# Loading the weights of eight subjects in two halves, ordering columns in the picks, and matmuls on zeros at the start

## The edit

The load of all weights into `weight_halves` is replaced by two loads straight into `weight_bank`: subjects 0 to 3 into the low partitions (SyncE's queue), 4 to 7 into the high ones (ScalarE's queue). ScalarE copies the first four to the high partitions in one operation, VectorE the other four to the low ones. The columns are put in their order by the picks, which read every second element, and both halves now have even columns first, so that the quarter that GpSimd sums is row 0 of the high half instead of row 1. TensorE multiplies zeros five times before its loop.

```diff
--- before.py
+++ after.py
@@ -8,6 +8,7 @@
 SLOTS = 8
 PICK_AHEAD = 4
 PRODUCTS = 2
+WARM_UP = 5
 
 
 def subject_residual_kernel(nc, x, subjects, weights, out):
@@ -27,18 +28,20 @@
     TILES = B // 2
     LAPS = TILES // SLOTS
     BANKS = T // PSUM_BANK_COLS
+    FIRST, SECOND = slice(0, S // 2), slice(S // 2, S)
     LOW, HIGH = slice(0, H), slice(H, C)
     add = mybir.AluOpType.add
 
     x_of_tile = x.rearrange("(n a) (h r) t -> n (a h) (r t)", a=2, r=R)
     out_of_tile = out.rearrange("(n a) (h r) t -> n (a h) (r t)", a=2, r=R)
 
+    weights_of_row = weights.rearrange("s (h r) d -> h s (r d)", r=R)
+
     with ExitStack() as ctx:
         x_ring = ctx.enter_context(nc.sbuf_tensor("x_ring", [C, SLOTS, R, T], f32))
 
-        weight_halves = ctx.enter_context(nc.sbuf_tensor("weight_halves", [C, S // 2, R, D], f32))
+        weight_bank = ctx.enter_context(nc.sbuf_tensor("weight_bank", [C, S, R, D], f32))
 
-        weight_bank = ctx.enter_context(nc.sbuf_tensor("weight_bank", [C, S, R, D], f32))
         weight_ring = ctx.enter_context(nc.sbuf_tensor("weight_ring", [C, SLOTS, R, D], f32))
         crossed = ctx.enter_context(nc.sbuf_tensor("crossed", [C, 2, T], f32))
         subject_row = ctx.enter_context(nc.sbuf_tensor("subject_row", [1, B], i32))
@@ -46,7 +49,9 @@
                    for i in range(PRODUCTS)]
 
         subjects_in = ctx.enter_context(nc.semaphore("subjects_in"))
-        weights_in = ctx.enter_context(nc.semaphore("weights_in"))
+        low_in = ctx.enter_context(nc.semaphore("low_in"))
+        high_in = ctx.enter_context(nc.semaphore("high_in"))
+        zeroed = ctx.enter_context(nc.semaphore("zeroed"))
         bank_low = ctx.enter_context(nc.semaphore("bank_low"))
         bank_high = ctx.enter_context(nc.semaphore("bank_high"))
         x_in = [ctx.enter_context(nc.semaphore(f"x_in{s}")) for s in range(SLOTS)]
@@ -65,8 +70,7 @@
 
         @block.sync
         def _(sp):
-            sp.dma_start(weight_halves[:, :, :, :],
-                         weights.rearrange("(i a) (h r) d -> (a h) i (r d)", a=2, r=R)).then_inc(weights_in, DMA_INC)
+            sp.dma_start(weight_bank[LOW, FIRST, :, :], weights_of_row[:, FIRST, :]).then_inc(low_in, DMA_INC)
             for t in range(TILES):
                 slot, lap = t % SLOTS, t // SLOTS
                 if lap:
@@ -76,32 +80,24 @@
         @block.vector
         def _(dve):
             dve.sem_inc(summed, PRODUCTS)
-            dve.wait_ge(weights_in, DMA_INC)
-            for i in range(S // 2):
-                for place, parity in ((0, 0), (1, 1)):
-                    cols = slice(place * H, (place + 1) * H)
-                    dve.tensor_copy(weight_bank[LOW, 2 * i, :, cols], weight_halves[LOW, i, :, parity::2])
-                    last = dve.tensor_copy(weight_bank[LOW, 2 * i + 1, :, cols], weight_halves[HIGH, i, :, parity::2])
-            last.then_inc(bank_low, 1)
+            dve.memset(crossed[:, 0, 0:PSUM_BANK_COLS], 0.0).then_inc(zeroed, 1)
+            dve.wait_ge(high_in, DMA_INC)
+            dve.tensor_copy(weight_bank[LOW, SECOND, :, :], weight_bank[HIGH, SECOND, :, :]).then_inc(bank_low, 1)
             with dve.Fori(0, LAPS) as lap:
                 for slot in range(SLOTS):
                     low, high = product[slot % PRODUCTS]
                     dve.wait_ge(multiplied, lap * SLOTS + (slot + 1))
                     dve.tensor_tensor(x_ring[LOW, slot, 0, :], low[LOW, :], x_ring[LOW, slot, 0, :], add)
-                    dve.tensor_tensor(x_ring[HIGH, slot, 0, :], high[HIGH, :], x_ring[HIGH, slot, 0, :], add)
+                    dve.tensor_tensor(x_ring[HIGH, slot, 1, :], high[HIGH, :], x_ring[HIGH, slot, 1, :], add)
                     dve.tensor_tensor(x_ring[LOW, slot, 1, :], low[HIGH, :], x_ring[LOW, slot, 1, :], add).then_inc(summed, 1)
 
         @block.scalar
         def _(act):
+            act.dma_start(weight_bank[HIGH, SECOND, :, :], weights_of_row[:, SECOND, :]).then_inc(high_in, DMA_INC)
             act.dma_start(subject_row[0:1, :], subjects.rearrange("(one b) -> one b", one=1)).then_inc(subjects_in, DMA_INC)
             act.sem_inc(copied, PRODUCTS)
-            act.wait_ge(weights_in, DMA_INC)
-            for i in range(S // 2):
-                for place, parity in ((0, 1), (1, 0)):
-                    cols = slice(place * H, (place + 1) * H)
-                    act.copy(weight_bank[HIGH, 2 * i, :, cols], weight_halves[LOW, i, :, parity::2])
-                    last = act.copy(weight_bank[HIGH, 2 * i + 1, :, cols], weight_halves[HIGH, i, :, parity::2])
-            last.then_inc(bank_high, 1)
+            act.wait_ge(low_in, DMA_INC)
+            act.copy(weight_bank[HIGH, FIRST, :, :], weight_bank[LOW, FIRST, :, :]).then_inc(bank_high, 1)
             for t in range(TILES + 1):
                 if t < TILES:
                     high = product[t % PRODUCTS][1]
@@ -123,16 +119,20 @@
 
                 for a, half in enumerate((LOW, HIGH)):
                     subject = pool.value_load(subject_row[0:1, bass.ds(tile * 2 + a, 1)], min_val=0, max_val=S - 1)
-                    done = pool.tensor_copy(weight_ring[half, slot, :, :], weight_bank[half, bass.ds(subject, 1), :, :])
+                    done = pool.tensor_copy(
+                        weight_ring[half, slot, :, :].rearrange("h r (q k) -> h r q k", q=2),
+                        weight_bank[half, bass.ds(subject, 1), :, :].rearrange("h s r (k q) -> h (s r) q k", q=2))
                 done.then_inc(picked, 1)
 
             def join(tile, slot):
 
                 pool.wait_ge(copied, tile + (PRODUCTS + 1))
-                pool.tensor_tensor(x_ring[HIGH, slot, 1, :], crossed[HIGH, slot % 2, :], x_ring[HIGH, slot, 1, :],
+                pool.tensor_tensor(x_ring[HIGH, slot, 0, :], crossed[HIGH, slot % 2, :], x_ring[HIGH, slot, 0, :],
                                    add).then_inc(joined, 1)
 
             pool.wait_ge(subjects_in, DMA_INC)
+            pool.wait_ge(low_in, DMA_INC)
+            pool.wait_ge(high_in, DMA_INC)
             pool.wait_ge(bank_low, 1)
             pool.wait_ge(bank_high, 1)
             for tile in range(PICK_AHEAD):
@@ -153,6 +153,11 @@
 
         @block.tensor
         def _(pe):
+
+            pe.wait_ge(zeroed, 1)
+            for _ in range(WARM_UP):
+                pe.matmul(product[0][0][:, 0:PSUM_BANK_COLS], crossed[:, 0, 0:D], crossed[:, 0, 0:PSUM_BANK_COLS],
+                          start=True, stop=True)
             with pe.Fori(0, LAPS) as lap:
                 for slot in range(SLOTS):
                     pe.wait_ge(picked, lap * SLOTS + (slot + 1))
```

## The computation

```python
# x: (128, 128, 1024) f32, subjects: (128,) in 0..7, weights: (8, 128, 128) f32
w = weights[subjects]
out = x + jnp.einsum('bct,bcd->bdt', x, w)
```

## Baseline

| | |
|---|---|
| median of 3 runs | 325.74 us (325.6 to 328.72) |
| the profiled execution | 325.64 us, span 323.5 us |
| PE, DVE, ACT, POOL busy | 238.4, 238.4, 70.3, 200.8 us |
| DMA | 134.80 MB, mean 417 GB/s |
| PE clock granted | 0.988 of full speed |

### Its profile

The page is one execution under the profiler, slowest core; times in us unless marked ns, Lnnn a source line. Parts: engine busy times, 40 slices in busy tenths (PEclk is TensorE's granted clock), DMA queues, the critical chain, the costliest instruction groups (busy, mean ns, idle before and its releaser), DMA issues.

```text
span 323.5 us, 3759 instructions
## 1 busy us (share of the span) xinstructions
PE 238.4 (74%) x1024; PEld 105.6 (33%) x1024; DVE 238.4 (74%) x208; ACT 70.3 (22%) x81; POOL 200.8 (62%) x197
## 2 busy tenths in 40 slices
PE   0599999987778768668677687686786777867850
PEld 0244444432333323323233333233332332332420
DVE  4089999997876876867768668677677686786771
ACT  5122332222121221221221212212212122122120
POOL 0368877787756656657557566575575665765541
PEclk9999999999999999999999999999999999999995
DMA  7999999999999999999999999999999999999995
GB/s 290 421 421 382 421 413 425 425 426 427 431 423 428 430 424 429 428 427 431 423 428 430 424 428 428 427 428 425 429 429 425 428 428 426 429 424 430 429 424 228
DMA packets 18967, 134.80 MB, mean 417 GB/s; under 512 B 2065, under 2 KB 2578, under 8 KB 2578
## 3 DMA queue, kind: packets, MB, share of 16 engines
q1 hardware_dynamic: 9744, 67.64, 50.0%
q10 hardware_dynamic: 9218, 67.11, 49.2%
HBM read 67.63 MB, written 67.11 MB: 417 GB/s over the span
## 4 chain that ended last, share of the span: by engine, by line
DMA 74%; PE 18%; ACT 2%; issue 1%; DVE 1%; DVEq 1%; POOLq 0%; POOL 0%
DMA out<-x_ring 46%; DMA x_ring<-x 27%; PE product L166 18%; DMA weight_halves<-weights 1%; DVE x_ring L92 1%; ACT weight_bank L102 1%; ACT weight_bank L103 1%; DVEq L36 1%; POOLq L125 0%; DVE x_ring L91 0%; ACT crossed L111 0%; POOL weight_ring L126 0%; DVE x_ring L90 0%; POOLq L126 0%; DVEq L86 0%
## 5 line engine op out<-in xcount | busy, mean ns | idle before, releaser
L166 PE MATMUL product<-x_ring,weight_ring 64*128 64x512 f32 x1024 | 238.4, 604 | 74.5 <-DMA x_ring<-x 61.3
L132 POOL TENSOR_TENSOR x_ring<-crossed,x_ring 64x1024 f32<-64x1024 f32 x64 | 150.4, 2350 | 91.1 <-ACT crossed L111 91.0
L166 PEld LDWEIGHTS product<-x_ring,weight_ring 64*128 64x128 f32 x1024 | 105.6, 188 | 206.5 <-issue 193.8
L90 DVE TENSOR_TENSOR x_ring<-product,x_ring 64x1024 f32<-64x1024 f32 x64 | 77.9, 1217 | 71.6 <-PE product L166 70.9
L111 ACT COPY crossed<-product 64x1024 f32<-64x1024 f32 x64 | 64.2, 1003 | 240.1 <-PE product L166 226.5
L91 DVE TENSOR_TENSOR x_ring<-product,x_ring 64x1024 f32<-64x1024 f32 x64 | 78.6, 1228 | 0.8
L92 DVE TENSOR_TENSOR x_ring<-product,x_ring 64x1024 f32<-64x1024 f32 x64 | 78.5, 1226 | 0.9
L126 POOL COPY weight_ring<-weight_bank 64x256 f32 x128 | 50.4, 394 | 24.2 <-issue 18.4
L83 DVE COPY weight_bank<-weight_halves 64x128 f32<-64x128 f32 x8 | 1.7, 218 | 4.7 <-DMA weight_halves<-weights 4.6
L102 ACT COPY weight_bank<-weight_halves 64x128 f32<-64x128 f32 x8 | 2.4, 302 | 2.0 <-DMA weight_halves<-weights 1.9
L103 ACT COPY weight_bank<-weight_halves 64x128 f32<-64x128 f32 x8 | 2.4, 298 | 0.1
## 6 DMA issues: line engine op xcount, KB each, us to landing
x_ring<-x SPq DMA_DIRECT2D x64, 1024.0 KB, 10.7
out<-x_ring ACTq DMA_DIRECT2D x64, 1024.0 KB, 19.1
weight_halves<-weights SPq DMA_DIRECT2D x1, 512.0 KB, 3.8
subject_row<-subjects ACTq DMA_DIRECT2D x1, 0.5 KB
```

The lines of the kernel that those rows point to most:

```text
L90: dve.tensor_tensor(x_ring[LOW, slot, 0, :], low[LOW, :], x_ring[LOW, slot, 0, :], add)
L132: pool.tensor_tensor(x_ring[HIGH, slot, 1, :], crossed[HIGH, slot % 2, :], x_ring[HIGH, slot, 1, :], add).then_inc(joined, 1)
L166: last = pe.matmul(product[slot % PRODUCTS][a][:, cols], weight_ring[half, slot, r, :], x_ring[half, slot, r, cols], start=r == 0, stop=r ...
```

## Expected

The prediction took the DMA engines, at 427 GB/s, to bound the kernel. From 325.7 us it subtracted 0.8 us of DMA starvation filled by earlier outputs, giving 324.9 us, range 323.8 to 326.2.

## Measured

New time over old: 0.9971, so close to no change.

| | kernel before | changed kernel |
|---|---|---|
| median | 327.38 us (20 runs, 325.6 to 328.89) | 325.99 us (20 runs, 325.5 to 326.71) |
| the profiled execution | 325.64 us, span 323.5 us | 325.69 us, span 323.9 us |
| DMA from 0 to 8 us | 286 GB/s | 216 GB/s |
| DMA from 22 to 60 us | 412 GB/s | 426 GB/s |

The ratio of the times is 0.9971, with a 95% interval of 0.9957 to 0.9984: the change is worth 0.3%, about 1 us. (The two medians alone, 1.39 us apart, give 0.9958, at the edge of that interval.) The two profiled executions, however, are equally long. The one of the kernel before is among its shortest, and the traces must be read with that in mind.

The account below looks back on a forecast made before the run.

Parts of the forecast that it names:

- What bounds the kernel: Steady stretch, 200 to 300 us: DMA engines always busy at 427 GB/s; 134.8 MB take 315.7 of the 323.5 us.
- The change moves the same bytes: Weight loads at the start: weights still read once, in two loads of 256 KB, other bank half copied on chip.
- The gain of 0.8 us: DMA starving for outputs: 0.7 us lost from 30 to 32 us at 287 GB/s, a few tenths in slices around.
- The times of the start: Bank ready near 6 us instead of 9.63, first matmul near 8 instead of 11.90, first output some 5 us sooner.
- The picks: POOL reads every second element: 3.1 us of work per 4.9 us tile, so a pick may take up to 1.25 us.
- The slow end of 362 us: Strided picks on POOL take four times as long, 1.6 us: 5.5 us per tile; slower by over 1%, chance 0.03.
- The total: Whole kernel: 325.7 - 0.8 = 324.9 us, range 323.8 to 326.2; chance 0.94 of lying within 1%.

## Review

### Why the prediction came out as it did

**The cause of the outcome.** The changed kernel is 0.3% faster (ratio 0.9971, 0.9957 to 0.9984), which is what is left of one gain, one loss and a part that the profile doesn't show. The gain: its first output leaves some 4.5 us sooner, which fills a hole in the DMA traffic between 22 and 60 us. Counting as lost DMA time the length of a window times (1 - GB/s / 427), where 427 GB/s is the steady rate, four traces of the kernel before lost 1.07 to 2.94 us there, a mean of 1.9; two of the changed kernel lost 0.09. The loss: the loads of the weights give two thirds of that back, for in the first 8 us the changed kernel loses 4.0 us of DMA time and the kernel before 2.6 to 2.8. Another 0.3 us goes into small differences elsewhere. The rest: 0.4 us lie outside the span of the profile, which is shorter than the time of the execution by 2.1 to 2.2 us in the kernel before and by 1.7 to 1.8 in the changed one. So 1.85 - 1.25 - 0.3 + 0.4 = 0.7 us, and that is the difference between the mean times of these traced executions, 326.6 and 325.9 us: more than half of it is the part without a known cause. (The medians of all executions are 1.4 us apart in the result and 0.8 in a later comparison.) Two edits show that the gain and the loss are real. With one weight load in the changed kernel its time fell by another 1.0 us, to 325.19 (ratio to the kernel before 0.9954). With 15 matmuls on zeros instead of five, and a first output at 24.43 us, it rose to 328.93, and 3.83 us were lost from 22 to 60 us.

**What bounds the kernel: right.** The prediction said that the DMA engines bound it at 427 GB/s and that only DMA time lost at the start can be won. From 60 to 300 us all eleven traces of the two kernels and their variants show 427 GB/s. Only the 0.4 us outside the span were won elsewhere.

**"The change moves the same bytes": true of the bytes, wrong of their time.** This step failed. The prediction let the loads cost nothing because the weights are still read once; they cost 1.0 to 1.3 us. As two loads of 64 partitions, 256 KB each, from two queues, they left the DMA engines at 216 GB/s over the first 8 us instead of 286, which is (286 - 216) / 427 * 8 = 1.3 us. Over all traces the four with half loads lose 3.4 to 4.0 us there and the seven with one load 2.5 to 2.9, in the mean 1.05 us apart. A part of that is the issue: the weight load held SyncE for 0.70 us instead of 0.42, so the first load of `x` was issued 0.28 us later. The rest lies in how the loads are moved, for the engines' busy share from 4 to 6 us is 1.14 at 283 GB/s. What of it is the number of partitions and what the second queue was not tried apart. The Trainium skill, "DMA: Bandwidth & Descriptors", Rules for kernel authors, says of two transfers to disjoint partition halves that they share the same engines, and advises: "Use one 128-partition transfer". The runs agree with that advice, with 1.0 us between the medians of the two forms.

**The gain of 0.8 us: right mechanism, too small.** This is the second step that failed. The gain was read from the dip of one trace, 287 GB/s from 30 to 32 us, with a few tenths for the slices around it. The same trace lost 1.33 us from 22 to 60 us in all, and it was one of the shortest executions of the kernel before (325.64 us, where the medians of later sets lie between 326.74 and 327.38). In the executions of 326.77 and 327.23 us the hole was 2.40 and 2.94 us, because PE reached its higher pace near 17.5 us instead of 15.5 and the first output left at 22.3 to 22.4 us instead of 21.1; the mean of four traces was 1.9. The Trainium skill, "TensorE: Matmul & The Clock Gate", Part 1, warns that the number of matmuls at the lower speed varies from run to run of one kernel; the traces agree that the number varies, with 8 and 12 matmuls in the same 2 us of two executions, though the granted clock reads 1.00 in both.

**The times of the start: half right.** The prediction had the bank ready near 6 us and the first matmul near 8; they came at 7.11 and 9.48, because the second load landed only at 6.38 us, while the old one of 512 KB landed at 4.6 to 5.2 in four traces. The copies took 1.04 us on ScalarE and 0.69 on VectorE, as the estimate of 1 us had it. With five matmuls on zeros ahead of them the first two tiles took 7.14 us instead of 8.86, as the prediction thought possible, and the first output left 4.2 us sooner, where some 5 were forecast.

**The picks: right.** A pick with every second element took 408 ns instead of 394, far from the 1.25 us at which POOL would have become the limit. The slow end of 362 us, which hung on picks four times as long, did not arise.

**The total: close by luck.** The forecast was 0.8 us under a start of 325.7, a ratio of 0.9974, and 0.9971 was measured. But the missed cost of 1.0 to 1.3 us and the gain that was taken 1.0 us too small nearly cancel, and 0.4 us outside the span of the profile came on top. As a time the forecast of 324.9 us was 1.1 us below the 325.99 measured, because the 325.74 of three runs was low for the kernel before: its median over 20 runs is 327.38 us, and 324.9 would have been 2.5 us under that, where 1.4 came.

**What stays open.** First, the spread of the kernel before, 3.3 us in 20 runs against 1.2 (of 12 later runs of the changed kernel one took 328.18 us), is not the speed of PE alone. With ten matmuls on zeros put into the kernel before, which kept PE from standing idle until tile 0, the times still went from 325.03 to 327.41 us; and one execution of the kernel before lost 1.1 us more than the first behind 300 us, a part of it in the last bytes, which one DMA engine moves alone. Second, the time of an execution exceeds its span by 2.1 to 2.2 us in all 69 executions of the kernel before whose spans were compared, and by 1.7 to 1.8 in all 86 of the kernels that have the zeroed tile and PE's wait for it, also without any matmul on it, and also with the old weight loads. So some 0.4 us of the gain lie outside what the profile shows. With the five matmuls on zeros put into the kernel before and nothing else, the time fell by 0.4 us (326.74 to 326.34) and the span by nothing (medians 324.6 and 324.55). Whether the zeroed tile, the wait or something else does it is not known, as no run has one of them alone. Third, the two half loads differ from the single one in partitions and in queues at once, and the single load lost half a microsecond more from 8 to 22 us, without a known cause.

### What to carry to other kernels

Where DMA bounds a kernel, look for the windows below the steady rate and add them up: only those can be won, here 1 to 3 us between 22 and 60 us of a kernel of 326. Judge a rearranged start by the rate of the DMA engines in its first microseconds, not by the bytes alone: one load of all 128 partitions with twice the copies behind it beat two half loads by 1.0 us. Matmuls on zeros speed up the first tiles only if PE isn't idle for long behind them: with 0.7 and 2.3 us in between the first two tiles took 7.14 us, and in a trace with 4.5 us the granted clock was down at 0.50 for them and they took 10.21. Set the span beside the time of each execution: a gain that is in the time and not in the span, as the 0.4 us here, can be taken for the effect of an edit that did nothing where it was meant to. And before sizing a gain of less than 1% from one trace, check where its time lies among the times of that kernel.

### What the runs showed of the hardware

- Two DMAs of 256 KB to 64 partitions each, in rows of 1 KB, issued from two queues, landed 4.0 to 4.6 and 5.3 to 5.8 us after their issue in four traces; one of 512 KB to 128 partitions, in the same rows, landed after 3.8 to 4.3 us in seven. In the changed kernel the engines were busy from 2 to 6 us for a share of 0.81 and 1.14 while they moved 172 and 283 GB/s.
- In the last 1 to 3 us before the last byte the DMA engines move 25 GB/s at a share of 0.06 in most traces: one of sixteen works alone, after the others have ended. How long it does differs between executions of one kernel.
- The moment at which the matmuls of the first tiles double their rate differs by 2 us between executions of one kernel (near 15.5 and near 17.5 us, at a granted clock that reads 1.00 throughout), and in a kernel bound by DMA it goes with 1.1 to 1.3 or 2.4 to 2.9 us of DMA time lost between 22 and 60 us.
- Of a delay of the first output, the end sees a part. From 16.95 to 24.43 us, that is 7.5 us, the median rose by 2.9 us: the queued loads cover most of the first 2.5 us (0.53 us lost at 19.47), and from 21.1 to 24.43 us the loss grows from 1.1 to 1.3 us to 3.83, some 0.8 for each us. It isn't a strict rule: with ten matmuls on zeros in the kernel before, a first output at 20.75 us went with 1.87 us lost.
- The time of an execution exceeded the span of its profile by 2.11 to 2.24 us in 69 executions of the kernel before and by 1.70 to 1.83 in 86 of the kernels that zero a tile and let PE wait for it.
